# Order of a step's matmuls in the second attention round: transposed pair, constants, score pair

### What is the reference?

```python
scores = jnp.einsum('bhqd,bhkd->bhqk', q, k) / math.sqrt(dh)    # round B; round A is the same with circulant q, k, v
attn = jax.nn.softmax(scores, axis=-1)
ctx = jnp.einsum('bhqk,bhkd->bhqd', attn, v)
...
QK = jnp.einsum('bqr,bkr->bqk', Q, K) / math.sqrt(R)
aw = jax.nn.softmax(QK, axis=-1)
topv, topi = jax.lax.top_k(aw, kk)                              # kk = 102 of 512
...
fused = sig * dense_output + (1.0 - sig) * sparse_output
```

### What does the change do?

In both rounds a step now issues its transposed pair first; before, the second round issued it behind the score pair. The constants belong to `s_pair` and stay at its head.

```diff
             def core(r, step):
-                if r == 0:
-                    for n in transposed(r, step):
-                        st_pair(r, n)
+                for n in transposed(r, step):
+                    st_pair(r, n)
                 if step < PAIRS:
                     s_pair(r, step)
                 elif r and step <= ROUND_END:
                     pe.wait_ge(sem("max_done"), 2 * PAIRS - 1)
                     keep_warm(wide[0], END_WARM[step - PAIRS])
-                if r:
-                    for n in transposed(r, step):
-                        st_pair(r, n)
                 if step in TURN_AT:
                     turns(r, TURN_AT[step])
                 if step in VALUES_AT:
                     values(r, *VALUES_AT[step])
```

### Where does the old version spend its time?

One profiled execution on the slowest core, in us unless ns is written; L12 is line 12 of the kernel. 1 busy time (PEld: TensorE's weight loads), 2 busy tenths in 40 slices (PEclk: granted clock), 3 DMA queues, 4 the chain that ended last, 5 costly groups with the idle time before them and its releaser, 6 DMA issues.

```text
span 227.3 us, 4811 instructions; the slowest of 8 cores (225.8 to 227.3 us)
## 1 busy us (share of the span) xinstructions
PE 213.9 (94%) x1761; PEld 126.2 (56%) x1761; DVE 179.1 (79%) x385; ACT 149.1 (66%) x338; POOL 76.5 (34%) x218
## 2 busy tenths in 40 slices
PE   7899999999999999899998999999999998599984
PEld 2436565566565458552454454565555545587654
DVE  6488867776676077848999999999999798495866
ACT  2412665665567644467999999999999966214522
POOL 5200002300000031212455665655566459622330
PEclk9999999999999999999999999999999999969999
DMA  6940000000000000000000000000000000000000
GB/s 89 226 161 3 0 0 3 4 0 1 3 3 0 0 3 0 0 0 3 3 0 4 0 0 3 0 3 0 6 0 0 4 0 3 0 0 0 3 0 25
DMA packets 1399, 3.14 MB, mean 14 GB/s; under 512 B 352, under 2 KB 992, under 8 KB 1376
## 3 DMA queue, kind: packets, MB, share of 16 engines
q1 hardware_dynamic: 1232, 2.77, 5.4%
q10 hardware_dynamic: 144, 0.07, 0.1%
HBM read 2.70 MB, written 0.13 MB: 12 GB/s over the span
## 4 chain that ended last, share of the span: by engine, by line
PE 69%; DVE 20%; POOL 6%; issue 3%; DMA 1%; ACT 1%; DVEq 0%
PE low L632 18%; PE sbank L603 14%; PE pv L674 12%; PE sbank L562 7%; DVE mpad L1019 4%; DVE W L1043 2%; POOL tied L496 2%; PE pv L655 2%; POOL left_tie L498 2%; PE low L726 2%; DVE junk L1180 2%; DVE top L1045 1%; PE low L562 1%; DMA x<-in_x 1%; PE low L745 1%
## 5 line engine op out<-in xcount | busy, mean ns | idle before, releaser
L1019 DVE TENSOR_REDUCE mpad<-sbank 128x2 f32<-128x1024 f32 x64 | 77.7, 1219 | 15.7 <-PE sbank L603 15.2
L848 ACT ACTIVATE pT<-low 128x512 f32<-128x512 f32 x122 | 66.5, 598 | 31.0 <-PE low L632 30.7
L632 PE MATMUL low<-qp,kx 32*128 32x256 f32 x488 | 77.9, 400 | 0.0
L603 PE MATMUL sbank<-kx,qm 32*128 32x512 f32 x256 | 72.1, 639 | 0.0
L632 PEld LDWEIGHTS low<-qp,kx 32*128 32x128 f32 x488 | 50.9, 184 | 14.2 <-ACT pT L848 6.8
L899 ACT ACTIVATE junk<-E,cand 128x512 bf16<-128x512 f32 x62 | 44.5, 726 | 0.2
L562 PE MATMUL sbank<-warm 128*128 128x512 bf16 x124 | 36.3, 398 | 2.2 <-POOL warm L437 1.4
L674 PE MATMUL pv<-pT,vp 128*32 128x256 f32 x512 | 33.8, 385 | 0.6 <-DVE ctxt L992 0.6
L603 PEld LDWEIGHTS sbank<-kx,qm 32*128 32x128 f32 x256 | 19.2, 182 | 14.2 <-issue 13.5
L562 PEld LDWEIGHTS sbank<-warm 128*128 128x128 bf16 x124 | 10.8, 102 | 21.3 <-issue 12.8
L674 PEld LDWEIGHTS pv<-pT,vp 128*32 128x32 f32 x512 | 13.5, 109 | 16.4 <-issue 9.3
(11 more groups left out here) (215 smaller groups left out, 270.1 us busy)
## 6 DMA issues: line engine op xcount, KB each, us to landing
w_B<-in_B SPq DMA_DIRECT2D x1, 896.0 KB, 11.3
row_pack<-in_rows SPq DMA_DIRECT2D x1, 704.0 KB, 8.3
w_A<-in_A SPq DMA_DIRECT2D x1, 576.0 KB, 10.2
x<-in_x SPq DMA_DIRECT2D x2, 128.0 KB, 2.9
w_first<-in_first SPq DMA_DIRECT2D x1, 206.0 KB, 5.1
out<-x_out SPq DMA_DIRECT2D x1, 64.0 KB, 1.6
out<-x_out ACTq DMA_DIRECT2D x1, 64.0 KB, 1.6
colp<-in_colp SPq DMA_DIRECT2D x1, 0.5 KB, 11.4
```

Source lines behind the costliest of these rows:

```text
L603: last = pe.matmul(sbank[n % 2][:, c, :], qm[g][lines, tokens], kx[K_OF[g]][lines, :], start=True, stop=True)
L632: last = pe.matmul(st_bank(r, item)[:, kt % 2 * HALF:(kt % 2 + 1) * HALF], kx[K_OF[g]][lines, kt * P:(kt + 1) * P], qp[u % 2][lines, :], s ...
L848: act.activation(pT[u % 2][:, j, 2 * a:2 * a + 2, :], st_bank(r, n).rearrange("p (k q) -> p k q", q=HALF), ACT.Exp, scale=SCALE).then_inc( ...
L1019: dve.tensor_reduce(lines[:, p % 2 * 2:p % 2 * 2 + 2, ONES_AT[g]], sbank[step % 2][:, :, :], AX.X, ALU.max, negate=True).then_inc(sem("max ...
```

### How long did it take before?

| | us |
|---|---|
| median of 3 runs (lowest to highest) | 228.78 (228.5 to 231.09) |
| the profiled execution, its own time | 229.01 |
| its span in the trace, slowest core | 227.3 |
| spans of all cores | 225.8 to 227.3 |
| PE busy | 213.9 (94%) |
| DVE busy | 179.1 (79%) |
| ACT busy | 149.1 (66%) |
| POOL busy | 76.5 (34%) |

### Did it help?

Slower: a run takes 9.8% more time than it did.

The changed kernel takes 251.61 us (median of 5 runs, 251.53 to 252.32) against 228.9 us (median of the 5 runs beside it): 1.098 times as long, 95% interval 1.0918 to 1.1042, 22.7 us more.

The account below looks back on a forecast made before the run. TensorE was taken to set the second round's pace, busy 10.00 of 10 us from 150 us on. Lost overlap, +23.5 us in steps 10 to 31 and +1 in steps 6 to 9, took 228.8 to 253.3 us, range 246 to 259.

Parts of the forecast that it names:

- The reason given for the loss: Steps 6 to 31, second round: constants on all 128 rows between the pairs end their overlap, 1.07 us each.
- Steps 10 to 31: Second round, 22 steps: each loses the overlap of its two pairs, 22 x 1.07 = +23.5 us.
- TensorE has no slack: Second round, steps 10 to 31: TensorE, busy 10.00 of 10 us, passes on each step's whole 1.07 us.
- Steps 6 to 9: Second round: held by VectorE's maxima at some 2.4 us a step, against 2.68 us after: +1 us.
- The other side: Overlap survives across the constants, ScalarE and VectorE wait less: about 227 us; chance of within 2% 0.04.

### Why was the prediction right, and where its terms were off?

It said that the kernel gets slower by 24.5 us, to 253.3, because a pair of matmul groups that had run side by side would no longer do so. The kernel took 251.61 us against 228.9, and the cause is that one, shown on the chip. Here a pair is the matmuls of one step for two heads, each head on 32 of the array's 128 rows (a strip): the score pair computes new scores, the transposed pair those of six steps earlier. The constants are two bf16 matmuls on constant data and all 128 rows, issued from step 6 on ahead of each score pair. A step issues one of each, and four steps are a unit.

**Main cause: the constants between the two pairs.** Before the change a step's transposed pair and score pair, on different 32-row strips of the array, passed together in 1.08 us. Each needs 1.06 to 1.07 us alone, and after the change each takes that, with 0.54 us of constants between. With the constants moved ahead of both pairs, and the transposed pair left first, the kernel was back at 228.86 us. In the old order, with only the constants moved between the pairs, it took 250.62 us. So what separates the pairs is worth at least 21.7 of the 22.7 us. The order alone, with the waits that come with it, cost nothing that could be measured (ratio 0.9999, 0.9975 to 1.0024); the last 1.0 us lies within the intervals of the two kernels' ratios (1.0905 to 1.0991, and 1.0918 to 1.1042).

**The reason given for the loss was incomplete.** The prediction named the constants' 128 rows, as if free strips would have kept the overlap. With constants on only the two strips of the following pair, as 32-row tiles, the overlap stayed (230.91 us, a step's three groups in 1.43 us); with one 64-row tile on the very same rows it was lost (251.44 us, 2.66 us). So rows in use are not enough to explain the wait; the change of tile size between neighbours does, though the number of constants and the place of their outputs differ too and were not tried apart. The Trainium skill, "TensorEngine Tiling (Array Packing)", section "Key Properties" under "Tiling Modes", says that changing the tiling mode, and not merely the tile, drains TensorE. These two kernels agree: 1.43 us for the three groups of a step with one size, 2.66 us with two.

**Steps 10 to 31: forecast +23.5 us, measured less.** The step that failed is "TensorE has no slack" there, at 1.07 us a step. Counting from the start of the score pair of step 10 to that of step 31, 21 x 1.07 = 22.5 us were forecast and 19.6 measured. In a unit of four steps the time went from 9.53 to 13.14 us, by 3.6 us and not 4.3. Most of the difference is a wait that the kernel before hid: once in each four steps, half of the transposed pair stood for ScalarE's exponential while the busy share of TensorE read 10.00 of 10. Five intervals between steps show it: 3.38, 3.19, 3.19, 2.85 and 2.80 us where others of their kind took 2.62, together 2.3 us. Longer steps swallow it. With two more constants in each step, which cost 0.43 us, this stretch grew by 6.7 us and not 21 x 0.43 = 9.0; that is the same slack, 2.3 us, measured without touching the overlap. The other 0.6 us (2.9 - 2.3) came mostly from the neighbours: in five steps nothing stands between a score pair and the next transposed pair, which has the same tile size, and the step takes 2.56 us where 1.62 + 1.07 = 2.69 were forecast.

**Steps 6 to 9: forecast +1 us, measured more.** To the start of step 10's score pair the forecast was 1.0 + 1.07 = 2.1 us, and 3.1 were measured. The prediction assumed that VectorE held all four steps at 2.4 us. But before the change step 7 came 1.62 us after step 6 (114.68 to 116.30 us), at TensorE's own pace; after the change it came 2.64 us after. The two errors have opposite signs, -2.9 and +1.0 us, and leave some 22.7 us of the 24.5; that they partly cancel is luck.

**The other side** was an overlap that survives across the constants, for 227 us. It exists, but for constants of the pairs' own tile size, and even then the kernel took 230.91 us.

**The 2.0 us that the 32-row constants left.** With them on two strips the kernel took 230.91 us against 228.94 before. The cause is the granted clock of single cores: in the profiled execution the slowest core had 0.50 (1.2 GHz) from 119 to 125 us, which cost it 2.3 us there against a core that kept 1.00. In each of the ten runs the slowest core had a mean clock of 0.976 to 0.985. The cores at 0.99 or more took 226.2 us, against 226.6 us before. Why the clock fell stays open: over the 20 us up to 118 us TensorE was busy for 19.57 us on the core that lost it, and for 19.59 us on one that did not.

### What carries over to other kernels?

Small matmuls that share the array are a property of neighbours in the queue: before moving anything, look at what then stands between them, and keep every filler of the same tile size or outside the group. Look at the clock of the slowest core before explaining a loss of some 2 us: here it was the whole of one. A TensorE that is 100% busy in the profile can still hold waits, since one strip's wait is hidden by another's work. Compare equal steps with one another and take the shortest as the pace.

### What did the runs show of the hardware?

- Matmuls on different strips did not start in the order of issue. With the transposed pair issued whole before the score pair, the score pair's first two records started at 146.39 us and the transposed pair's other six at 146.68 us or later, and both pairs took 1.09 us together.
- Two bf16 constants of 512 columns behind fp32 matmuls took 0.54 us and four 0.97 us: by difference some 0.21 us each, and 0.11 us once for the whole group.
- fp32 pairs on both sides of bf16 constants still overlap them if all are 32-row tiles (three groups in 1.43 us).
- A single core's granted clock fell to 0.50 (1.2 GHz) from 119 to 125 us while the seven others kept 1.00; two score matmul records that took 0.59 us at 1.00 took 1.06 to 1.09 us.
